# Indirect gathers of 128 rows in place of 125 in a two-layer graph network

## The chip, the cores and the metric

The kernel runs on one core of a Trainium2 chip. A core has four engines that compute, each with its own stream of instructions: TensorE (PE, matmuls; its weight loads are shown as PEld), VectorE (DVE), ScalarE (ACT) and GpSimd (POOL). SyncE (SP) only issues transfers here. The engines wait for each other on semaphores. Transfers run on 16 DMA engines; an indirect gather, which fetches rows whose numbers stand in a tile, is issued by POOL. The metric is the device time of one execution in microseconds (us).

## What is computed

A graph of 3125 nodes with 32 features each has 53125 edges (src, dst), sorted by dst. Two layers follow each other, each on the layer-normalised, rectified features, each added to x. Cut to what matters:

```python
h = jnp.maximum(_layernorm(x, axis=-1), 0.0)
x = x + _L0_gnn_ref(h, edge_index, edge_attr_4, edge_attr_32, ...)
h = jnp.maximum(_layernorm(x, axis=-1), 0.0)
x = x + _L1_gnn_ref(h, edge_index, ...)

# L0: one 8x8 weight set per edge and path from a small MLP of edge_feat;
#     messages from the rows s[src], v[src]; sums per dst
h = jax.nn.relu(edge_feat @ W1 + b1)
w = (h @ W2 + b2).reshape(e, 4, MUL, MUL)
s_e = s[src]
v_e = v[src]
out0 = jax.ops.segment_sum(m0, dst, num_segments=n)
# L1: two graph convolutions, each the mean of x[src] over the edges of a dst
summed = jax.ops.segment_sum(x[src], dst, num_segments=num_nodes)
return agg @ W_l + b + x @ W_r
```

## The kernel before

The edges are cut into 425 tiles of 125, five tiles to a group, 85 groups. All edge tiles have 125 partitions, one edge on each. As dst is sorted, the edges of a group fall into a window of 48 nodes; a one-hot matrix of dst per tile turns the sum over edges into a matmul, and DVE adds the 48 columns to an accumulator (acc or stack). The inputs are such that one pass over the groups is enough.

There are three loops over the edges, one after another, with a short stretch between them (layer norm, small matmuls, a store of the node table to HBM from which the next loop gathers).

**The edge loop** (layer 0; phase 0 in the code) goes over the 85 groups. ACT copies the five columns of source indices of a group from src_all into one of two tiles src_slot (L456). POOL issues five gathers, one per tile, each of 125 rows of 128 B from the table in HBM into gath, also two tiles (gather, L373). DVE takes dprod from it (factor_d, L876), ACT the factors z_av and z_sd (L498, L500). PE makes the edge weights (L629, L642), DVE multiplies and sums them into messages (L892 to L916), and PE sums these by window (L654). On DVE, factor_d of the next group stands between the products of a group (L892, L894, L898) and their sum (L908). POOL's gather for group n waits for its indices and for the readers of group n - 2.

**The two window loops** (the two convolutions of layer 1; phases 1 and 2) go over 17 units of five groups. Three groups of a unit (15 tiles) are not gathered: DVE writes one-hot matrices of source and destination (row_hot L1023, column_hot L1025), PE multiplies them into counts (count_group, L719), ACT copies the counts (L552, L554), and PE multiplies the node features by them (counted_window, L730). The other two groups of a unit are gathered: ACT copies their indices into pool_src (L532), POOL issues ten gathers per unit into pool_rows, two tiles of five (L404), and PE sums them by window (pooled_window, L743). DVE adds each window (L1003).

The order on each engine is that of the program text. Within a unit PE goes count_group, counted_window and pooled_window of the unit before, count_group, counted_window, count_group, counted_window, pooled_window. A gather adds 16 to its semaphore when it has landed; a group is there when five have.

In all there are 425 gathers in the edge loop and 2 x 170 in the window loops, 765.

Of the kernel before, what the change touches and what calls it, by code (L numbers as in the profile page):

```python
# [13 lines left out]
U32 = mybir.dt.uint32  # L14
ACT = mybir.ActivationFunctionType
# [3 lines left out]
NODES, EDGES, FEAT = 3125, 53125, 32  # L19
MUL = 8  # L20
# [5 lines left out]
TILE = 125  # L26
BLOCKS = NODES // TILE
TILES = EDGES // TILE
GROUP = 5
# [10 lines left out]
UNIT = 5  # L40
COUNTED, POOLED = (0, 1, 3), (2, 4)
# [29 lines left out]
def gnn(nc, x_in, src_in, dst_tiles_in, dst_groups_in, ef_t_in, sh_in, w1_in, b1_in, w2_in, si0_in, si1_in,  # L71
        sage1_in, sage1_b_in, sage2_in, sage2_b_in, const_in, columns_in, out):
    ctx = ExitStack()
    with ctx:
        def sb(name, shape, dt=F32):
            return ctx.enter_context(nc.sbuf_tensor(name, shape, dt))
# [24 lines left out]
        sage2_b = sb("sage2_b", [TILE, FEAT])  # L101

        src_all = sb("src_all", [TILE, TILES], U32)
        src_slot = [sb(f"src_slot{s}", [TILE, GROUP], U32) for s in range(2)]
        dst_raw = sb("dst_raw", [TILE, TILES], I32)
        dst_f = sb("dst_f", [TILE, TILES])
        dst_rel = sb("dst_rel", [TILE, TILES])
# [22 lines left out]
        inv = sb("inv", [TILE, BLOCKS])  # L130
        inv_deg = sb("inv_deg", [ROWS, NODES])

        gath = [sb(f"gath{s}", [TILE, GROUP, FEAT]) for s in range(2)]
        ef = [sb(f"ef{s}", [128, GEDGES]) for s in range(2)]
        hid = [sb(f"hid{s}", [128, GEDGES]) for s in range(2)]
        dprod = sb("dprod", [TILE, GROUP, 3, MUL])
        z_av = [sb(f"z_av{s}", [TILE, GROUP, FEAT]) for s in range(2)]
        z_sd = [sb(f"z_sd{s}", [TILE, GROUP, 2, MUL]) for s in range(2)]
# [7 lines left out]
        src_p = sb("src_p", [TILE, TILES])  # L146
        src_b = sb("src_b", [TILE, TILES])
        key = sb("key", [TILE, TILES])
        pool_src = [sb(f"pool_src{s}", [TILE, GROUP], U32) for s in range(2)]
        pool_rows = [sb(f"pool_rows{s}", [TILE, GROUP, FEAT]) for s in range(2)]  # L150
        pool_hot = [sb(f"pool_hot{s}", [TILE, GROUP, WINDOW]) for s in range(2)]
        parts = sb("parts", [TILE, BLOCKS, 128], BF16)
        row_hot = sb("row_hot", [TILE, COUNTED_TILES, 128], BF16)
# [15 lines left out]
        pooled_ps = psum[:FEAT, 7, 0:WINDOW]  # L169
# [39 lines left out]
        src_copied = sem("src_copied")  # L209
# [3 lines left out]
        factors_ready = sem("factors_ready")  # L213
# [127 lines left out]
        @block.gpsimd  # L341
        def _(pool):
            gps = nc.gpsimd

            gps.memset(eps[:, :], EPS).then_inc(eps_ready, 1)
            gps.memset(si[:, :], 0.0).then_inc(si_zeroed, 1)
            gps.memset(ones[:, :], 1.0)
            gps.memset(w1[:, :], 0.0)
            gps.memset(ef[0][:, :], 0.0)
            gps.memset(ef[1][:, :], 0.0)  # L350
            gps.memset(sage2[:, :], 0.0)
            gps.memset(w2[:, :], 0.0).then_inc(zeroed, 1)
            gps.memset(h1_t[:, :], 0.0)
            for s in range(2):
                gps.memset(msg[s][:, :, DEG:ROWS], 1.0)
                gps.memset(hid[s][:, :], 1.0)
            gps.memset(acc[:, :], 0.0).then_inc(filled, 1)
            gps.memset(stack[:, :], 0.0)
            gps.memset(parts[:, :, ROWS:128], 0.0)
            gps.memset(row_hot[:, :, TILE:128], 0.0).then_inc(sage_filled, 1)  # L360
            n_pass = passes(pool)

            def gather(group):

                i, n, s, use, _, third = group(0)
                pool.wait_ge(src_copied, n + 1)
                if third:
                    pool.wait_ge(d_read, n - 1)
                    pool.wait_ge(factors_ready, n - 1)
                pool.wait_ge(table_in[0], 16)  # L370
                pool.nop(nofuse=True)
                for t in range(GROUP):
                    pool.indirect_dma_start(  # L373
                        out=gath[s][:, t, :], out_offset=None, in_=tables[0],
                        in_offset=bass.IndirectOffsetOnAxis(ap=src_slot[s][:, t:t + 1], axis=0),
                    ).then_inc(gathered[s], 16)

            def end(group, j):
                pool.wait_ge(added[0], (j + 1) * GROUPS)

            over_groups(pool, n_pass, nothing, gather, end)

            for ph in (1, 2):

                high, mid, low = (parts[:, :, k * FEAT:(k + 1) * FEAT] for k in range(PARTS))
                pool.wait_ge(h_ready[1] if ph == 1 else y_ready, 1)
                gps.tensor_copy(high, h[:, :, :]).then_inc(parts_step, 1)
                pool.wait_ge(parts_step, (ph - 1) * 3 + 1)
                gps.tensor_tensor(xc[:, :, :], h[:, :, :], high, ALU.subtract).then_inc(parts_step, 1)
                pool.wait_ge(parts_step, (ph - 1) * 3 + 2)  # L390
                gps.tensor_copy(mid, xc[:, :, :]).then_inc(parts_step, 1)
                pool.wait_ge(parts_step, (ph - 1) * 3 + 3)
                gps.tensor_tensor(low, xc[:, :, :], mid, ALU.subtract).then_inc(parts_ready[ph - 1], 1)

                def unit(u, n, k, last, ph=ph):

                    for s, q in enumerate(POOLED):
                        pool.wait_ge(pool_src_ready[ph - 1][s], n + 1)
                        if k:
                            pool.wait_ge(summed[ph], turn(n - 1, q))  # L400
                        pool.wait_ge(table_in[ph], 16)
                        pool.nop(nofuse=True)
                        for t in range(GROUP):
                            pool.indirect_dma_start(  # L404
                                out=pool_rows[s][:, t, :], out_offset=None, in_=tables[ph],
                                in_offset=bass.IndirectOffsetOnAxis(ap=pool_src[s][:, t:t + 1], axis=0),
                            ).then_inc(pool_in[ph - 1][s], 16)

                def end(j, n, ph=ph):
                    pool.wait_ge(added[ph], n * UNIT)  # L410

                over_units(pool, n_pass, nothing, unit, end)

        @block.scalar
        def _(act):
# [35 lines left out]
            def copy_src(group):  # L451

                i, n, s, use, _, third = group
                if third:
                    act.wait_ge(gathered[s], use * (16 * GROUP))
                nc.scalar.copy(src_slot[s][:, :], src_all[:, bass.ds(i * GROUP, GROUP)]).then_inc(src_copied, 1)  # L456

            def relu(group):

# [31 lines left out]
            def factors(group):  # L491

                i, n, s, use, _, third = group
                act.wait_ge(gathered[s], (use + 1) * (16 * GROUP))
                if third:
                    act.wait_ge(weights_read, n - 1)
                for t in range(GROUP):
                    nc.scalar.activation(z_av[s][:, t, :], gath[s][:, t, :], ACT.Copy,  # L498
                                         scale=sh_all[:, bass.ds(i * GROUP + t, 1), 0])
                nc.scalar.copy(z_sd[s][:, :, 0, :], gath[s][:, :, 0:MUL]).then_inc(factors_ready, 1)  # L500

            def ahead(group):

# [23 lines left out]
            for ph in (1, 2):  # L527
                def copy_pool_src(u, n, s, k, ph=ph):

                    if k:  # L530
                        act.wait_ge(pool_in[ph - 1][s], n * (16 * GROUP))
                    nc.scalar.copy(pool_src[s][:, :], src_all[:, bass.ds((u * UNIT + POOLED[s]) * GROUP, GROUP)]  # L532
                                   ).then_inc(pool_src_ready[ph - 1][s], 1)

                def pool_one_hot(u, n, s, k, ph=ph):
# [41 lines left out]
                if ph == 1:  # L577

                    for k, a in enumerate(range(0, NODES, CHUNK)):
                        w = min(CHUNK, NODES - a)  # L580
                        act.wait_ge(sage1_summed, k + 1)
                        last = nc.scalar.activation(h1_t[0:HID1, a:a + w], psum[:HID1, k, 0:w], ACT.Relu,
                                                    bias=sage1_b[:, 0:1])
# [8 lines left out]
        def _(pe):  # L592
# [28 lines left out]
            for ph in range(3):  # L621
# [85 lines left out]
                else:  # L707
# [27 lines left out]
                    def pooled_window(n, s, first, ph=ph):  # L735

                        pe.wait_ge(pool_hot_ready[ph - 1], n * 2 + (s + 1))
                        pe.wait_ge(pool_in[ph - 1][s], (n + 1) * (16 * GROUP))
                        if not first:

                            pe.wait_ge(added[ph], turn(n, POOLED[0]) if s else turn(n - 1, POOLED[1]))
                        for t in range(GROUP):
                            last = nc.tensor.matmul(pooled_ps, pool_rows[s][:, t, :], pool_hot[s][:, t, :],  # L743
                                                    start=(t == 0), stop=(t == GROUP - 1))
                        last.then_inc(summed[ph], 1)

# [37 lines left out]
        def _(dve):  # L784
            vec = nc.vector
# [85 lines left out]
            def factor_d(group):  # L871

                i, n, s, use, _, _ = group
                shc = shc_all[:, bass.ds(i * GROUP, GROUP), :]
                dve.wait_ge(gathered[s], (use + 1) * (16 * GROUP))
                vec.tensor_tensor(dprod[:, :, :, :], gath[s][:, :, MUL:FEAT].rearrange("p t (m i) -> p t m i", m=3),  # L876
                                  shc.unsqueeze(3).to_broadcast([TILE, GROUP, 3, MUL]), ALU.mult).then_inc(d_read, 1)

            def sum_factor_d(group):
# [246 lines left out]
```

## Time and profile before

| what | value |
|---|---|
| median of 3 runs | 1300.75 us (1298.85 to 1302.65) |
| span of the profiled execution, first to last instruction | 1303.3 us |
| DVE busy | 1003.0 us, 77% |
| POOL busy | 962.0 us, 74% |
| PE busy | 958.4 us, 74% |
| ACT busy | 582.2 us, 45% |
| DMA engines, mean | 20 GB/s |

The profile shows one execution. Its own time is given as its span only; the span is 2.5 us above the median of the runs. Busy counts the time that an engine works on instructions; the time in which it issues, branches or waits for a semaphore is not in it. A gather is shown on POOL for the time that POOL itself works on it; the transfer comes after. The row of a group of instructions gives, behind the first bar, busy time and the mean of one in ns, and behind the second the idle time of the engine right ahead of them, and what ended it ("issue" is a gap in which the engine waited for nothing that the profile shows).

### The profile page before, as it was taken

How to read it: one execution, taken by the hardware profiler on the slowest of the kernel's cores; microseconds unless marked ns; L12 is line 12 of the kernel's file. 1: busy time of each engine (PE TensorE's matmuls, PEld its weight loads, DVE VectorE, ACT ScalarE, POOL GpSimd, SP SyncE). 2: the span in 40 equal slices, each digit the busy share in tenths (PEclk: the TensorE clock that was granted, in tenths of full speed). 3: DMA queues.
4: the chain of work that ended last, by engine and by line, in shares of the span. 5: the costliest groups of instructions: out<-in, count | busy, mean ns of one | idle time of the engine just before them, and what ended most of it. 6: DMA issues, size and time to landing. Idle time of an engine off the chain costs nothing.

```text
span 1303.3 us, 26906 instructions
## 1 busy us (share of the span) xinstructions
PE 958.4 (74%) x7016; PEld 637.4 (49%) x7016; DVE 1003.0 (77%) x1995; ACT 582.2 (45%) x1980; POOL 962.0 (74%) x794
## 2 busy tenths in 40 slices
PE   2676767777777767777786787777777588778774
PEld 1454545545554545555465454444545255455443
DVE  6588888888888888888887968676753977777762
ACT  2444554554445455445441444444442254445441
POOL 4878787878788787878752688788782678888873
PEclk9788898888878888888875889999987698999997
DMA  2111111111111111111101111111110011111111
GB/s 95 22 21 21 23 22 21 24 21 21 21 24 21 21 24 21 21 21 24 21 12 28 32 12 11 11 11 11 11 12 4 19 13 11 11 11 11 11 11 19
DMA packets 31117, 25.48 MB, mean 20 GB/s; under 512 B 23045, under 2 KB 23488, under 8 KB 30996
## 3 DMA queue, kind: packets, MB, share of 16 engines
q0 software_dynamic: 24480, 13.13, 9.6%
q1 hardware_dynamic: 5452, 10.30, 3.0%
q10 hardware_dynamic: 1160, 1.74, 0.5%
q8 instruction: 12, 0.20, 0.1%
q14 instruction: 13, 0.11, 0.0%
HBM read 22.67 MB, written 1.61 MB: 19 GB/s over the span
## 4 chain that ended last, share of the span: by engine, by line
PE 15%; POOL 13%; issue 12%; DMA 12%; DVE 5%; ACT 1%; DVEq 1%; POOLq 0%; ACTq 0%
POOL pool_rows L404 11%; DMA pool_rows<-table,pool_src 9%; PE psum L719 6%; PE psum L743 3%; POOL gath L373 3%; DMA gath<-table,src_slot 2%; DVE column_hot L1025 2%; PE psum L730 1%; PE psum L654 1%; PE psum L629 1%; PE psum L775 1%; PE psum L678 1%; DVE row_hot L1023 1%; PE psum L611 1%; PE psum L771 1%
## 5 line engine op out<-in xcount | busy, mean ns | idle before, releaser
L373 POOL DMA_INDIRECT gath<-table,src_slot x425 | 516.1, 1214 | 146.8 <-issue 112.9
L404 POOL DMA_INDIRECT pool_rows<-table,pool_src x340 | 422.6, 1243 | 119.2 <-issue 94.5
L719 PE MATMUL psum<-column_hot,row_hot 125*128 125x432 bf16 x1530 | 315.0, 362 | 18.5 <-DVE column_hot L1025 12.3
L1025 DVE TENSOR_SCALAR column_hot<-columns,key 125x1200 bf16<-125x1200 int16 x510 | 307.6, 603 | 0.0
L908 DVE TENSOR_REDUCE msg<-prod 125x240 f32<-125x1920 f32 x85 | 306.6, 3607 | 0.1
L1023 DVE TENSOR_SCALAR row_hot<-columns,src_p 125x125 bf16<-125x125 int16 x510 | 184.9, 363 | 119.1 <-PE psum L719 118.8
L642 PE MATMUL psum<-w,hid 128*125 128x256 f32 x850 | 252.5, 453 | 1.2 <-DVE prod L898 1.2
L654 PE MATMUL psum<-hot,msg 125*96 125x48 f32 x850 | 104.4, 277 | 164.4 <-DVE msg L916 162.6
L719 PEld LDWEIGHTS psum<-column_hot,row_hot 125*128 125x128 bf16 x1530 | 152.5, 105 | 148.0 <-issue 35.7
L465 ACT ACTIVATE hid<-psum,b 64x500 f32<-64x500 f32 (+1 forms) x170 | 78.7, 511 | 314.0 <-PE psum L629 314.0
L642 PEld LDWEIGHTS psum<-w,hid 128*125 128x125 f32 x850 | 185.7, 228 | 53.7 <-issue 17.7
L654 PEld LDWEIGHTS psum<-hot,msg 125*96 125x96 f32 x850 | 93.8, 190 | 195.5 <-DVE msg L916 194.9
L471 ACT ACTIVATE distance<-const,dst_rel 125x48 f32<-125x48 f32 x765 | 189.2, 326 | 0.5
L629 PE MATMUL psum<-ef,w 128*64 128x500 f32 (+1 forms) x340 | 141.8, 554 | 3.2 <-ACT h_t L442 2.2
L552 ACT CAST counts<-psum 128x432 f16<-128x432 f32 x102 | 52.9, 519 | 158.8 <-PE psum L719 158.3
L743 PE MATMUL psum<-pool_hot,pool_rows 125*32 125x48 f32 x680 | 45.9, 220 | 95.1 <-DMA pool_rows<-table,pool_src 95.1
L498 ACT ACTIVATE z_av<-gath,sh_all 125x32 f32<-125x32 f32 x425 | 98.9, 311 | 11.5 <-DMA gath<-table,src_slot 11.0
L730 PEld LDWEIGHTS psum<-counts,parts 125*128 125x128 bf16 x2550 | 78.7, 96 | 40.8 <-DVE stack L1003 16.4
L730 PE MATMUL psum<-counts,parts 125*128 125x48 f16 x2550 | 82.0, 184 | 22.0 <-DVE stack L1003 12.1
L876 DVE TENSOR_TENSOR dprod<-gath,shc_all 125x120 f32<-125x120 f32 x85 | 24.3, 285 | 94.9 <-DMA gath<-table,src_slot 94.9
L894 DVE TENSOR_TENSOR prod<-psum,z_av 125x960 f32<-125x960 f32 x85 | 97.2, 1144 | 0.0
L629 PEld LDWEIGHTS psum<-ef,w 128*64 128x64 f32 x340 | 48.0, 163 | 77.0 <-issue 70.6
(109 smaller groups left out, 640.2 us busy)
## 6 DMA issues: line engine op xcount, KB each, us to landing
gath<-table,src_slot POOLq DMA_INDIRECT x425, 2.7
ef<-in_ef_t_dram SPq DMA_DIRECT2D x85, 78.1 KB, 2.0
pool_rows<-table,pool_src POOLq DMA_INDIRECT x340, 2.7
table<-h ACTq DMA_DIRECT2D x3, 390.6 KB
inv_deg<-inv_row SPq DMA_DIRECT2D x1, 1171.9 KB, 7.2
sh_all<-in_sh_dram SPq DMA_DIRECT2D x1, 830.1 KB
x<-in_x_dram SPq DMA_DIRECT2D x1, 390.6 KB
out_dram<-h ACTq DMA_DIRECT2D x1, 390.6 KB
```

The source lines that it names most:

```text
L373: pool.indirect_dma_start(out=gath[s][:, t, :], out_offset=None, in_=tables[0], in_offset=bass.IndirectOffsetOnAxis(ap=src_slot[s][:, t:t ...
L404: pool.indirect_dma_start(out=pool_rows[s][:, t, :], out_offset=None, in_=tables[ph], in_offset=bass.IndirectOffsetOnAxis(ap=pool_src[s][: ...
L471: last = nc.scalar.activation(to[:, t, :], iota[:TILE, :], ACT.Abs, bias=dst_rel[:, bass.ds(i * GROUP + t, 1)])
L498: nc.scalar.activation(z_av[s][:, t, :], gath[s][:, t, :], ACT.Copy, scale=sh_all[:, bass.ds(i * GROUP + t, 1), 0])
L629: last = nc.tensor.matmul(ps, w1[:, :], ef[s][:, a:z], start=True, stop=True)
L642: last = nc.tensor.matmul(weights_ps[s][:, t, :], hid[s][:, t * TILE:(t + 1) * TILE], w2[:, :], start=True, stop=True)
L654: last = nc.tensor.matmul(window_ps, msg[s][:, t, :], hot[s][:, t, :], start=(t == 0), stop=(t == GROUP - 1))
L719: last = nc.tensor.matmul(counts_ps[c][:, i, 0:z - a], row_hot[:, e, :], column_hot[:, e, a:z], start=(t == 0), stop=(t == GROUP - 1))
L730: last = nc.tensor.matmul(counted_ps, parts[:, b, :], counts[c][:TILE, b * WINDOW:(b + 1) * WINDOW], start=(b == 0), stop=(b == BLOCKS - 1))
L908: vec.tensor_reduce(msg[s][:, :, 0:SUMS].rearrange("p t (c o) -> p t c o", c=PATHS), prod[:, :, :, :, :].rearrange("p t c i o -> p t c o i ...
L1023: vec.tensor_scalar(row_hot[:, e, 0:TILE], columns[:TILE, 0:TILE], src_p[:, bass.ds(tile, 1)], None, ALU.is_equal)
L1025: vec.tensor_scalar(column_hot[:, e, :], columns[:TILE, :], key[:, bass.ds(tile, 1)], None, ALU.is_equal).then_inc(edges_hot[ph - 1], 1)
```

## The change

Every tile of the gathers gets 128 partitions in place of 125: the two index tiles of each kind (src_slot, pool_src) and the two row tiles of each kind (gath, pool_rows). The gathers at L373 and L404 take whole tiles, so that each of the 765 fetches 128 rows. POOL writes zero into all four index tiles once, among the memsets at the start; ACT's copies of the indices write partitions 0 to 124, so that partitions 125 to 127 keep index zero and fetch row 0 of the table. All readers of gath and pool_rows take partitions 0 to 124. The instructions of the other engines and the order on every engine are the same; POOL has four more memsets.

```diff
-        src_slot = [sb(f"src_slot{s}", [TILE, GROUP], U32) for s in range(2)]
+        src_slot = [sb(f"src_slot{s}", [128, GROUP], U32) for s in range(2)]
...
-        gath = [sb(f"gath{s}", [TILE, GROUP, FEAT]) for s in range(2)]
+        gath = [sb(f"gath{s}", [128, GROUP, FEAT]) for s in range(2)]
...
-        pool_src = [sb(f"pool_src{s}", [TILE, GROUP], U32) for s in range(2)]
-        pool_rows = [sb(f"pool_rows{s}", [TILE, GROUP, FEAT]) for s in range(2)]
+        pool_src = [sb(f"pool_src{s}", [128, GROUP], U32) for s in range(2)]
+        pool_rows = [sb(f"pool_rows{s}", [128, GROUP, FEAT]) for s in range(2)]
...
             for s in range(2):
+                gps.memset(src_slot[s][:, :], 0)
+                gps.memset(pool_src[s][:, :], 0)
                 gps.memset(msg[s][:, :, DEG:ROWS], 1.0)
...
-                nc.scalar.copy(src_slot[s][:, :], src_all[:, bass.ds(i * GROUP, GROUP)]).then_inc(src_copied, 1)
+                nc.scalar.copy(src_slot[s][0:TILE, :], src_all[:, bass.ds(i * GROUP, GROUP)]).then_inc(src_copied, 1)
...
-                    nc.scalar.activation(z_av[s][:, t, :], gath[s][:, t, :], ACT.Copy,
+                    nc.scalar.activation(z_av[s][:, t, :], gath[s][0:TILE, t, :], ACT.Copy,
...
-                            last = nc.tensor.matmul(pooled_ps, pool_rows[s][:, t, :], pool_hot[s][:, t, :],
+                            last = nc.tensor.matmul(pooled_ps, pool_rows[s][0:TILE, t, :], pool_hot[s][:, t, :],
```

The copies into pool_src (L532) and z_sd (L500) and the product dprod (L876) are cut to 0:TILE in the same way.

## Rows read from the trace of the kernel before

**Rows 1.** The page's head: span, and each engine's busy time and share.
```profile
span 1303.3 us, 26906 instructions
...
PE 958.4 (74%) x7016; PEld 637.4 (49%) x7016; DVE 1003.0 (77%) x1995; ACT 582.2 (45%) x1980; POOL 962.0 (74%) x794
```

**Rows 2.** Busy time by stretch: the edge loop and the two window loops.
```profile
core 0: us, PE busy (x) PEld busy (x) DVE busy (x) ACT busy (x) POOL busy (x), PEclk, DMA share, GB/s
39.20:677.40 638.20, 472.63 (x2002) 319.46 (x2000) 544.27 (x668) 315.37 (x1258) 508.75 (x420) 0.84 0.15 22
715.80:985.70 269.90, 210.36 (x2370) 132.27 (x2368) 191.27 (x591) 121.69 (x339) 212.74 (x170) 0.90 0.12 15
1017.00:1285.70 268.70, 206.27 (x2370) 130.88 (x2370) 193.72 (x596) 121.65 (x339) 209.82 (x170) 0.92 0.11 11
```

**Rows 3.** Groups of instructions: the gathers of the edge loop and the window loops.
```profile
L373 POOL DMA_INDIRECT gath<-table,src_slot x425 | 516.1, 1214 | 146.8 <-issue 112.9 <-ACT src_slot L456 34.0
L404 POOL DMA_INDIRECT pool_rows<-table,pool_src x340 | 422.6, 1243 | 119.2 <-issue 94.5 <-PE psum L743 14.0 <-ACT pool_src L532 10.7
```

**Rows 4.** Who waited for whom: us in total, times, longest us.
```profile
PE psum L654 <- DVE msg L916: 162.6, 66, 7.4
...
PE psum L743 <- DMA pool_rows<-table,pool_src: 95.1, 46, 5.6
DVE dprod L876 <- DMA gath<-table,src_slot: 94.9, 85, 7.3
...
POOL pool_rows L404 <- PE psum L743: 14.0, 9, 5.9
...
POOL pool_rows L404 <- ACT pool_src L532: 10.7, 21, 2.3
```

**Rows 5.** Timeline of POOL in the edge loop: start, duration, idle before.
```profile
303.78 1.21 POOL L373 DMA_INDIRECT gath<-table,src_slot  x1 [0.31 <-issue]
...
309.85 1.21 POOL L373 DMA_INDIRECT gath<-table,src_slot  x1 [0.30 <-issue]
```

**Rows 6.** Timeline of DVE in the same stretch.
```profile
310.73 0.81 DVE L898 TENSOR_TENSOR prod<-psum,z_sd 125x640 f32<-125x640 f32 x1
312.74 0.28 DVE L876 TENSOR_TENSOR dprod<-gath,shc_all 125x120 f32<-125x120 f32 x1 [1.21 <-DMA gath<-table,src_slot]
```

**Rows 7.** Transfers: the gathers' queue (packets, MB, share); issue to landing, us.
```profile
q0 software_dynamic: 24480, 13.13, 9.6%
...
gath<-table,src_slot POOLq DMA_INDIRECT x425, 2.7
```

**Rows 8.** Timelines of POOL and DVE in the first window loop.
```profile
861.03 1.21 POOL L404 DMA_INDIRECT pool_rows<-table,pool_src  x1 [0.30 <-issue]
...
861.62 0.62 DVE L1023 TENSOR_SCALAR row_hot<-columns,src_p 125x125 bf16<-125x125 int16 x1
...
863.80 0.26 DVE L1023 TENSOR_SCALAR row_hot<-columns,src_p 125x125 bf16<-125x125 int16 x1 [1.26 <-PE psum L719]
```

**Rows 9.** Timeline of PE, same loop, and the clock of two stretches (PEclk).
```profile
846.90 0.66 PE L743 MATMUL psum<-pool_hot,pool_rows 125*32 125x48 f32 x10 [3.19 <-DMA pool_rows<-table,pool_src]
847.49 4.29 PE L719 MATMUL psum<-column_hot,row_hot 125*128 125x432 bf16 x15
...
852.25 2.70 PE L719 MATMUL psum<-column_hot,row_hot 125*128 125x432 bf16 x15
...
847.50:849.50 2.00, 2.00 (x8) 0.91 (x8) 0.68 (x3) 1.27 (x5) 1.70 (x2) 0.50 0.15 17
852.25:854.95 2.70, 2.70 (x29) 1.63 (x25) 2.70 (x9) 1.06 (x3) 2.09 (x3) 1.00 0.12 13
```

**Rows 10.** Groups of instructions: the matmuls of count_group.
```profile
L719 PE MATMUL psum<-column_hot,row_hot 125*128 125x432 bf16 x1530 | 315.0, 362 | 18.5 <-DVE column_hot L1025 12.3 <-ACT counts L554 4.5 <-ACT counts L552 1.1
```

**Rows 11.** Timeline of POOL at the start: the last memset, the first gather.
```profile
12.69 0.18 POOL L360 MEMSET row_hot<- 125x45 bf16 x1
...
30.36 1.37 POOL L373 DMA_INDIRECT gath<-table,src_slot  x1 [17.50 <-ACT src_slot L456]
```

More of the change, by code:

```diff
@@ L497, in factors @@
                 for t in range(GROUP):
-                    nc.scalar.activation(z_av[s][:, t, :], gath[s][:, t, :], ACT.Copy,
+                    nc.scalar.activation(z_av[s][:, t, :], gath[s][0:TILE, t, :], ACT.Copy,
                                          scale=sh_all[:, bass.ds(i * GROUP + t, 1), 0])
-                nc.scalar.copy(z_sd[s][:, :, 0, :], gath[s][:, :, 0:MUL]).then_inc(factors_ready, 1)
+                nc.scalar.copy(z_sd[s][:, :, 0, :], gath[s][0:TILE, :, 0:MUL]).then_inc(factors_ready, 1)
             def ahead(group):
@@ L531, in copy_pool_src @@
                         act.wait_ge(pool_in[ph - 1][s], n * (16 * GROUP))
-                    nc.scalar.copy(pool_src[s][:, :], src_all[:, bass.ds((u * UNIT + POOLED[s]) * GROUP, GROUP)]
+                    nc.scalar.copy(pool_src[s][0:TILE, :], src_all[:, bass.ds((u * UNIT + POOLED[s]) * GROUP, GROUP)]
                                    ).then_inc(pool_src_ready[ph - 1][s], 1)
@@ L875, in factor_d @@
                 dve.wait_ge(gathered[s], (use + 1) * (16 * GROUP))
-                vec.tensor_tensor(dprod[:, :, :, :], gath[s][:, :, MUL:FEAT].rearrange("p t (m i) -> p t m i", m=3),
+                vec.tensor_tensor(dprod[:, :, :, :], gath[s][0:TILE, :, MUL:FEAT].rearrange("p t (m i) -> p t m i", m=3),
                                   shc.unsqueeze(3).to_broadcast([TILE, GROUP, 3, MUL]), ALU.mult).then_inc(d_read, 1)
```

## The prediction

> **What bounds the kernel now.** I read the busy shares first, then the three loops apart, then who waits in each. By the shares no engine is full: DVE is busy for 77% of the span, POOL and PE for 74% [rows 1]. But the three loops fill 638.2 + 269.9 + 268.7 = 1176.8 of the 1303.3 us [rows 2], and in each of them POOL is close to full once the gap in front of each of its gathers is counted. One gather takes 1.214 us on POOL in the edge loop and 1.243 us in the two window loops [rows 3], and the next one starts 0.30 us after its end, with nothing to wait for ("issue") [rows 5].
>
> Edge loop: the window from the first to the last of the 85 uses of a gathered group holds 84 groups, so 638.2 / 84 = 7.60 us per group. Five gathers make 5 x (1.214 + 0.304) = 7.59 us. POOL sets the pace. The reader sees it in one group: the gathers that start at 303.78 and follow without a stop until 309.85 feed the dprod at 312.74, and DVE, done with its last product at 310.73 + 0.81 = 311.54, sat idle for 1.21 us until they landed [rows 5, 6]. DVE waits there in all 85 groups, 94.9 us in sum [rows 4].
>
> Window loops: 17 units each with ten gathers, so 340 gathers. POOL is busy with them for 422.6 us and idle in front of them for 119.2 us, of which 94.5 us are the 0.30 us gaps [rows 3]; without about 3 us ahead of the first ones that is 15.8 us per unit. Waits on ACT or PE are 10.7 and 14.0 us of it [rows 4], so POOL sets this pace too. The engine that waits is PE: 95.1 us in 46 places, for pool_rows [rows 4].
>
> So each microsecond that a gather costs POOL less is a microsecond off the path, 765 times, until DVE (edge loop) or PE (window loops) becomes the later one.
>
> **The change: the gathers.** Each gather has 128 rows in place of 125, 2.4% more. What matters is how 125 rows are dealt out. The gather queue carried 24480 packets, 13.13 MB [rows 7]: per gather 32 packets, two for each of 16 DMA engines, and 17163 B. The rows are 125 x 128 B = 16000 B. The rest fits one layout: five engines take 25 rows each, the other eleven are given 25 small entries of 4 B as well (1100 B), and all sixteen write a 4 B completion: 16000 + 1100 + 64 = 17164 B. So POOL seems to write 16 x 25 = 400 entries for 125 rows. 128 rows go evenly into 16 x 8, and 128 entries would do: 8 steps in place of 25.
> The Trainium skill, page "DMA: Bandwidth & Descriptors", section "Why a DMA increments its semaphore by 16 and not by 1", has this as a rule: the number of engines is the largest one up to 16 that divides the slowest dimension, and its example for 128 partitions is 16. By that rule 125 gives five engines, and the 17163 B above agree; that 128 gives sixteen, no run here shows yet.
>
> What a step costs has no row of its own, since all 765 gathers have one shape. The bounds: if all of the 1.21 us went with the steps, 8 / 25 of it would be left, 0.39 us; if it went with the rows, it would be 1.21 x 128 / 125 = 1.24 us. Between them lies what DVE shows. In the window loops the small one-hot row_hot takes 0.26 us, but the one that starts at 861.62 took 0.62 us and ended at 862.24, which is where the gather of 861.03 ended (861.03 + 1.21) [rows 8]; from 860 to 871 us this happens three times, each time with the end at the end of a gather. So in the last part of a gather POOL holds something that DVE needs, for at least 0.62 - 0.26 = 0.36 us and at most 0.62 us. I take this part for the writing of the entries, the work that goes with the steps. It would shrink to 8 / 25 and save 17 / 25 of 0.36 to 0.62 us, 0.24 to 0.42 us. I take the middle, 0.33 us: a gather of 0.88 us in the edge loop.
>
> Edge loop: 425 x 0.33 = 140 us on POOL. DVE allows less: of its 94.9 us of waiting the first 7.3 us stand ahead of the first group, which leaves 87.6 us, 1.04 us per group; a gather that is 0.21 us shorter takes all of it. Then DVE is late next, at 7.60 - 1.04 = 6.56 us per group. Ahead of the first group another 5 x 0.33 = 1.6 us go. Sum 89 us. PE keeps up there: it waits 162.6 us for DVE's messages as it is [rows 4].
>
> Window loops: 340 x 0.33 = 112 us on POOL, 3.3 us per unit. PE without its wait for pool_rows needs 15.8 - 95.1 / 34 = 13.0 us per unit, POOL then 12.5. PE is late next, and the saving ends at about 95 us; it takes 0.28 us per gather to reach it. At 0.24 us it is 82 us, and still POOL.
>
> **The change: the rest.** Four memsets of 128 x 5 are put on POOL among the others; POOL ends these at 12.69 + 0.18 us and then has nothing to do for 17.50 us until the first indices [rows 11], so they cost nothing unless ACT's first copy came 17 us earlier. The copies of indices and all readers still take 125 partitions, with the same instructions. The three extra rows add 3 x 128 B to 16000; a transfer has about 1.5 us from the end of POOL's part to its landing (2.7 - 1.21) [rows 3, 7], and with 8 instead of 25 rows on an engine it should not grow. Each shorter hold also frees DVE, but DVE isn't late in the window loops.
>
> Sum: 89 + 95 = 184 us. The span of the profiled execution is 1303.3 us [rows 1], 0.2% above the median of the runs, 1300.75; no time outside it is shown. 1303.3 - 184 = 1119 us, and 1117 us on the scale of the median. With 0.24 us per gather it is 1129 us.
> On the same page, section "Latency and other measured facts", the Trainium skill gives about 1 us for the software's part ahead of the first byte. An estimate from that figure: a gather of 1.0 us would save 89 us in the edge loop and 0.21 x 340 = 71 us in the others, and the time would be 1141 us; no row here shows it.
>
> **The rivals.** (a) **PE also gets faster.** Behind a wait of 3.19 us for pool_rows, 15 matmuls of L719 took 4.29 us, with a granted clock of 0.50 (the lower of the two levels, 1.2 GHz); the 15 at 852.25, with no wait ahead, took 2.70 us at 1.00 [rows 9]. All 102 such groups take 315.0 us [rows 10], 40 us more than 102 x 2.70. If these 40 us (1.2 per unit) go with the waits, and a gather gets 0.40 us shorter, so that POOL isn't in the way at 13.0 - 1.2 = 11.8 us per unit, the time is 1117 - 40 = 1077 us. For it: the slow groups do follow waits. Against it: with 0.33 us POOL holds PE up again at 12.5.
> (b) **Half the price.** The hold of DVE may begin with something that doesn't go with the steps (ringing the engines, say). With 0.11 us saved per gather, 47 + 37 = 84 us go and the time is 1217 us; POOL bounds all loops still.
> (c) **Rows count, not steps: slower.** If POOL works off 128 rows one by one, a gather costs 2.4% more, 0.029 us and 0.030 us. As POOL sets all three paces, 425 x 0.029 + 340 x 0.030 = 22.5 us come on top: 1323 us. It decides from 0.005 us more per gather on (4 us in all). For it: the only thing that the program text says is that there are three more rows. Against it: the 1163 B per gather that aren't rows.
> (d) **It does nothing.** POOL's 1.21 us is a fixed cost, whatever the layout: 1301 us. For it: nearly every gather shown takes the same 1.21 us [rows 5]. Against it: all have one shape, so that says little, and POOL's hold of DVE looks like work.
>
> **How the numbers follow.** Forecast, both savings at or near their ends: 0.55, 1117 us, on its own 1095 to 1140. (a) 0.14, 1077 us. (b) 0.16, 1217 us. (c) 0.10, 1323 us. (d) 0.05, 1301 us. The range leaves out (c) and (d), 0.15, and reaches from (a) with a little room to (b): 1070 to 1220 us. Runs of this kernel spread by 0.3%, which is about what a measurement can tell from no change. Faster by over 0.3%: 0.85; within 0.3%: 0.05; slower by over 0.3%: 0.10.
>
> **What would show it.** In the changed kernel's trace: the gather queue still with 24480 packets but 128 x 128 + 64 = 16448 B per gather, 12.58 MB; the mean gather at 0.79 to 0.97 us with the same 0.30 us gap; row_hot held by some 0.1 us in place of 0.36; dprod's wait for gath near zero and 6.6 us per group; pooled_window's wait for pool_rows far below 95 us and 13 us per unit. A gather of 1.24 us would make (c) right, a gather that is short while the groups stay at 7.6 us would mean that POOL didn't set the pace. It would be wrong most easily in the price of a step.

## The result: 1186.57 us, the edge loop as forecast, the window loops not

The changed kernel takes 1186.57 us (median of 4 runs, 1183.3 to 1190.92) beside 1301.51 us for the kernel before: the ratio is 0.911, 95% interval 0.909 to 0.913. The forecast was 1117 us, its range 1070 to 1220 us. The profiled execution took 1183.3 us, its span is 1181.4 us, 121.9 us shorter than before. The page's head and the gathers' queue:

```profile
span 1181.4 us, 26910 instructions
...
PE 906.6 (77%) x7016; PEld 603.0 (51%) x7016; DVE 953.2 (81%) x1995; ACT 576.1 (49%) x1980; POOL 822.9 (70%) x798
...
q0 software_dynamic: 24480, 12.58, 7.1%
```

POOL is busy for 139 us less than in [rows 1], DVE for 50 us less. The queue carries as many packets as in [rows 7] and 12.58 MB, to the last digit the 16448 B per gather of the forecast: the rows now lie on sixteen engines, and no small entries go along. (All line numbers behind L356 are two higher than before.) The three loops, columns as in [rows 2], the second and third from the first gather's start to the last one's end:

```profile
37.80:580.30 542.50, 421.86 (x2001) 285.31 (x2000) 537.65 (x668) 313.99 (x1264) 396.26 (x419) 0.92 0.13 25
619.48:884.70 265.22, 213.88 (x2370) 133.75 (x2368) 171.09 (x591) 119.27 (x339) 208.34 (x170) 0.89 0.09 15
916.44:1163.88 247.44, 201.80 (x2370) 129.16 (x2370) 171.13 (x596) 120.62 (x339) 188.64 (x170) 0.93 0.08 12
```

Against [rows 2] the edge loop is 638.2 - 542.5 = 95.7 us shorter, and its first group comes 1.4 us earlier. The two window loops together are only 269.9 + 268.7 - 265.2 - 247.4 = 26 us shorter. They had been worth as much as the edge loop in the forecast.

The gathers, as groups of instructions, answer to [rows 3]:

```profile
L375 POOL DMA_INDIRECT gath<-table,src_slot x425 | 402.2, 946 | 162.1 <-issue 122.4 <-ACT src_slot L458 39.7
L406 POOL DMA_INDIRECT pool_rows<-table,pool_src x340 | 397.0, 1168 | 118.9 <-issue 97.5 <-PE psum L745 14.5 <-ACT pool_src L534 6.9
```

In the edge loop a gather costs 0.946 us in place of 1.214. In the window loops the same gather costs 1.168 us on the mean, though the median of these 340 is 0.945 and the longest is 4.71: some of them are held. The waits, as in [rows 4]:

```profile
DVE row_hot L1025 <- PE psum L721: 131.7, 87, 5.4
...
PE psum L745 <- DMA pool_rows<-table,pool_src: 74.5, 36, 4.5
...
DVE dprod L878 <- DMA gath<-table,src_slot: 8.8, 2, 6.2
```

DVE's wait for gath has gone from 94.9 us in 85 places to 8.8 us in 2. PE's wait for pool_rows has only gone from 95.1 to 74.5 us. In the edge loop DVE is now late: it is busy for 537.65 of the 542.50 us. The timeline shows it too (start, duration):

```profile
308.73 0.81 DVE L900 TENSOR_TENSOR prod<-psum,z_sd 125x640 f32<-125x640 f32 x1
309.46 0.26 DVE L878 TENSOR_TENSOR dprod<-gath,shc_all 125x120 f32<-125x120 f32 x1
```

dprod starts 0.08 us before the end of the product ahead of it (308.73 + 0.81 = 309.54). Where it had to wait, as in [rows 6], that overlap was lost too. So the group takes 542.5 / 84 = 6.46 us, not the 6.56 us that the waits alone gave.

What holds the gathers of the window loops shows in the timelines of POOL, DVE and PE in the first of them:

```profile
690.11 2.84 POOL L406 DMA_INDIRECT pool_rows<-table,pool_src  x1 [0.30 <-issue]
693.25 0.94 POOL L406 DMA_INDIRECT pool_rows<-table,pool_src  x1 [0.30 <-issue]
```

```profile
687.08 0.25 DVE L1025 TENSOR_SCALAR row_hot<-columns,src_p 125x125 bf16<-125x125 int16 x1
...
692.31 0.51 DVE L1027 TENSOR_SCALAR column_hot<-columns,key 125x1200 bf16<-125x1200 int16 x1
696.68 0.26 DVE L1025 TENSOR_SCALAR row_hot<-columns,src_p 125x125 bf16<-125x125 int16 x1 [3.85 <-PE psum L721]
```

```profile
694.56 0.61 PE L745 MATMUL psum<-pool_hot,pool_rows 125*32 125x48 f32 x10 [2.53 <-DMA pool_rows<-table,pool_src]
```

From 687.08 to 692.31 + 0.51 = 692.82 us DVE's operations follow each other without a gap, each starting before the one ahead ends; this run began at 686.35. The gather that starts in the middle of it takes 2.84 us and ends at 692.95, 0.13 us after DVE. The next one, with DVE waiting, takes 0.94 us. Two gathers of this group were held (the one before took 2.27 us), so its rows were late by 3.2 us, and PE waited for them for 2.53 us.

But a run of DVE doesn't hold every gather, nor always to its end. The gather of 2.27 us ended in the middle of the run, and the one of 622.11 went through another run (618.58 to 637.07) in its ordinary time:

```profile
687.54 2.27 POOL L406 DMA_INDIRECT pool_rows<-table,pool_src  x1 [0.30 <-issue]
622.11 0.94 POOL L406 DMA_INDIRECT pool_rows<-table,pool_src  x1 [0.30 <-issue]
```

```profile
689.61 0.24 DVE L1025 TENSOR_SCALAR row_hot<-columns,src_p 125x125 bf16<-125x125 int16 x1
689.78 0.51 DVE L1027 TENSOR_SCALAR column_hot<-columns,key 125x1200 bf16<-125x1200 int16 x1
622.70 0.38 DVE L1025 TENSOR_SCALAR row_hot<-columns,src_p 125x125 bf16<-125x125 int16 x1
```

The first gather ended at 687.54 + 2.27 = 689.81, while both of the operations shown for it were running. At the end of the second, 623.05, it was DVE that was held: row_hot took 0.38 in place of 0.24 to 0.26 us, until 623.08 (the forecast had some 0.1 us for this hold). In all, 150 gathers of the two loops start in such a run with 0.95 us or more of it left; 94 of them take at most 1.15 us, and 36 take over 2 us, which are all that do. Of these 36, 14 end 0.12 to 0.13 us after the run, 7 end 0.82 to 0.83 us after it, and 15 while it still goes on. So every long hold stands in a run of DVE, but a run is not enough to make one.

### The profile page after: what moved, and what is told of

It is laid out like the page before. It is cut to its first block, busy times and chain, and to the rows that moved or that the text cites. A ratio compares the mean times of both kernels' runs of the same rounds, so it can differ in the third digit from the quotient of the medians.

```text
span 1181.4 us, 26910 instructions
## 1 busy us (share of the span) xinstructions
PE 906.6 (77%) x7016; PEld 603.0 (51%) x7016; DVE 953.2 (81%) x1995; ACT 576.1 (49%) x1980; POOL 822.9 (70%) x798
## 3 DMA queue, kind: packets, MB, share of 16 engines
q0 software_dynamic: 24480, 12.58, 7.1%
## 4 chain that ended last, share of the span: by engine, by line
issue 31%; DVE 23%; PE 17%; POOL 11%; DMA 11%; DVEq 6%; ACT 1%; POOLq 0%; ACTq 0%; SPq 0%
POOL pool_rows L406 10%; DMA pool_rows<-table,pool_src 9%; PE psum L721 7%; DVE prod L896 5%; DVE prod L900 5%; DVEq L866 4%; PE psum L745 3%; DVE prod L894 2%; DVE column_hot L1027 2%; PE psum L732 2%; DVE z_sd L884 1%; DVE msg L918 1%; PE psum L777 1%; PE psum L680 1%; DVE acc L871 1%
## 5 line engine op out<-in xcount | busy, mean ns | idle before, releaser
L375 POOL DMA_INDIRECT gath<-table,src_slot x425 | 402.2, 946 | 162.1 <-issue 122.4
L406 POOL DMA_INDIRECT pool_rows<-table,pool_src x340 | 397.0, 1168 | 118.9 <-issue 97.5
L721 PE MATMUL psum<-column_hot,row_hot 125*128 125x432 bf16 x1530 | 315.0, 362 | 17.8 <-DVE column_hot L1027 12.0
L1027 DVE TENSOR_SCALAR column_hot<-columns,key 125x1200 bf16<-125x1200 int16 x510 | 267.8, 525 | 0.0
L1025 DVE TENSOR_SCALAR row_hot<-columns,src_p 125x125 bf16<-125x125 int16 x510 | 137.0, 269 | 132.7 <-PE psum L721 131.7
L644 PE MATMUL psum<-w,hid 128*125 128x256 f32 x850 | 222.5, 412 | 0.0
L656 PE MATMUL psum<-hot,msg 125*96 125x48 f32 x850 | 94.9, 261 | 120.6 <-DVE msg L918 120.4
L644 PEld LDWEIGHTS psum<-w,hid 128*125 128x125 f32 x850 | 164.5, 202 | 41.3 <-issue 14.2
L656 PEld LDWEIGHTS psum<-hot,msg 125*96 125x96 f32 x850 | 84.1, 174 | 153.9 <-DVE msg L918 153.7
L631 PE MATMUL psum<-ef,w 128*64 128x500 f32 (+1 forms) x340 | 128.4, 509 | 3.1 <-ACT h_t L444 2.1
L745 PE MATMUL psum<-pool_hot,pool_rows 125*32 125x48 f32 x680 | 45.4, 219 | 75.2 <-DMA pool_rows<-table,pool_src 74.5
L500 ACT ACTIVATE z_av<-gath,sh_all 125x32 f32<-125x32 f32 x425 | 98.6, 312 | 6.2 <-DMA gath<-table,src_slot 6.2
L556 ACT CAST counts<-psum 128x768 f16<-128x768 f32 x102 | 82.1, 805 | 0.0
```

The costliest lines, as they stand in the source:

```text
L375: pool.indirect_dma_start(out=gath[s][:, t, :], out_offset=None, in_=tables[0], in_offset=bass.IndirectOffsetOnAxis(ap=src_slot[s][:, t:t ...
L406: pool.indirect_dma_start(out=pool_rows[s][:, t, :], out_offset=None, in_=tables[ph], in_offset=bass.IndirectOffsetOnAxis(ap=pool_src[s][: ...
L631: last = nc.tensor.matmul(ps, w1[:, :], ef[s][:, a:z], start=True, stop=True)
L644: last = nc.tensor.matmul(weights_ps[s][:, t, :], hid[s][:, t * TILE:(t + 1) * TILE], w2[:, :], start=True, stop=True)
L656: last = nc.tensor.matmul(window_ps, msg[s][:, t, :], hot[s][:, t, :], start=(t == 0), stop=(t == GROUP - 1))
L721: last = nc.tensor.matmul(counts_ps[c][:, i, 0:z - a], row_hot[:, e, :], column_hot[:, e, a:z], start=(t == 0), stop=(t == GROUP - 1))
```

## The experiments

The two theories behind the window loops: **P**, a gather can't be finished while DVE's one-hot operations follow each other without a gap (as worded this is too strong, as the counts above show; what is left to test is that such runs can hold a gather, and that gaps end it); **Q**, the loops are held by the order of ACT's copies and PE's waits, and the long gathers are a symptom. The price of a gather was tested first.

**126 and 127 rows.** All four tiles get 126, or 127, partitions:

```diff
-        gath = [sb(f"gath{s}", [128, GROUP, FEAT]) for s in range(2)]
+        gath = [sb(f"gath{s}", [126, GROUP, FEAT]) for s in range(2)]
...
```

> 126 rows per gather, one padding row. Theory A (POOL's time goes with the steps, rows divided by the largest number of engines up to 16 that divides them): 126 = 14 x 9, 9 steps. A line through 25 steps at 1.212 us and 8 steps at 0.944 us (15.8 ns per step, 0.818 us fixed) gives 0.96 us per gather in the edge loop, and the queue carries 126 x 128 + 2 x 9 x 4 + 64 = 16264 B per gather, 12.44 MB; time about as with 128 rows, 1187 us. Theory B (128 is special because the tile fills all partitions): 1.2 us per gather as with 125, time 1300 us.

> 127 rows per gather, two padding rows; 127 is prime. Theory A: one engine, 127 steps, 0.818 + 127 x 0.0158 = 2.8 us per gather; POOL bounds all loops, 765 x (2.8 + 0.3) = 2380 us and about 2500 us in all; with the landing of 127 rows on one engine on top. Theory B: between 1.2 (125 rows) and 0.94 us (128), time under 1310 us.

Measured: 1196.58 us with 126 rows, 2324.8 us with 127 (one run each). The queue and the gathers of the edge loop (min / median / max in ns), first with 126, then with 127 rows:

```profile
q0 software_dynamic: 24480, 12.44, 6.0%
...
L375 POOL DMA_INDIRECT gath<-table,src_slot x425: 995/999/1155, 30.3 to 592.2; - x142
```

```profile
q0 software_dynamic: 61200, 18.31, 39.2%
...
L375 POOL DMA_INDIRECT gath<-table,src_slot x425: 2544/2548/2704, 30.4 to 1243.7; - x142
```

Theory A holds, B falls: one row less than 128 costs 1.6 us per gather. Between 25 steps (1.212 us) and 127 steps (2.548 us) lie 13.1 ns per step, with 0.885 us fixed; for 9 steps this gives 1.003 us, and 0.999 us was measured. For the 8 steps of 128 rows it gives 0.990 us, where 0.944 us was measured: the case in which all sixteen engines have rows is another 0.05 us cheaper; why isn't shown. The entries for engines without rows show in the bytes: with one engine busy, 127 x 128 + 15 x 127 x 4 + 64 = 23940 B per gather, 18.31 MB.

With 127 rows the hold of DVE has grown too, in the timelines of POOL and DVE:

```profile
1498.85 2.55 POOL L406 DMA_INDIRECT pool_rows<-table,pool_src  x1 [0.30 <-issue]
```

```profile
1499.44 1.98 DVE L1025 TENSOR_SCALAR row_hot<-columns,src_p 125x125 bf16<-125x125 int16 x1
1499.60 2.12 DVE L1027 TENSOR_SCALAR column_hot<-columns,key 125x1200 bf16<-125x1200 int16 x1
1501.64 0.29 DVE L1025 TENSOR_SCALAR row_hot<-columns,src_p 125x125 bf16<-125x125 int16 x1
```

row_hot, 0.26 us by itself, lasts until 1501.42, which is the gather's end (1501.40), so it was held for 1.72 us; 127 x 13.1 ns are 1.66 us. In [rows 8] it was 0.36 us; 25 x 13.1 ns are 0.33 us. The hold is the part that goes with the steps, as the forecast took it.

**Each loop by itself.** Tiles of 125 partitions go back into the window loops (first) or the edge loop (second):

```diff
-        pool_rows = [sb(f"pool_rows{s}", [128, GROUP, FEAT]) for s in range(2)]
+        pool_rows = [sb(f"pool_rows{s}", [TILE, GROUP, FEAT]) for s in range(2)]
...
-        gath = [sb(f"gath{s}", [128, GROUP, FEAT]) for s in range(2)]
+        gath = [sb(f"gath{s}", [TILE, GROUP, FEAT]) for s in range(2)]
```

> 128 rows in the edge loop alone, 125 in the window loops. If the two parts add up as the two traces show them (638.2 to 542.5 us there), the saving is 96 us: 1205 us, gathers of 0.94 us in the edge loop and 1.24 us mean in the window loops. If the window loops' own saving depends on what happens earlier (clock, state), it lands elsewhere.

> 128 rows in the window loops alone, 125 in the edge loop. If the two parts add up, the saving is 26 us: 1275 us, with some gathers of 1.3 to 4.7 us in the window loops (mean 1.17 us) though the median is 0.94. As first predicted it would have been 95 us: 1206 us.

Measured: 1204.49 us, ratio 0.926 (0.924 to 0.927), and 1272.46 us, ratio 0.975 (0.971 to 0.980). The gathers of the window loops, with the edge loop changed alone, then with the window loops changed alone:

```profile
L406 POOL DMA_INDIRECT pool_rows<-table,pool_src x340 | 417.3, 1227 | 119.1 <-issue 89.6
```

```profile
L406 POOL DMA_INDIRECT pool_rows<-table,pool_src x340 | 395.5, 1163 | 118.9 <-issue 97.2
```

So the run with the edge loop changed is 97 us faster and the one with the window loops changed 29 us. The sum, 126 us, is 11 us more than both together gave. The traces show where it lies: in each run the loops left at 125 rows came out about 5 us shorter as well, with gathers of 1.203 in place of 1.214 us (edge loop) and 1.227 in place of 1.243 us (window loops). Why isn't shown. The window loops fall short by themselves, with the edge loop as it was.

**Less work for DVE.** column_hot is cut to its first 125 columns, and the rest is set to zero once on POOL:

```diff
+            gps.memset(column_hot[:, :, TILE:COUNTS], 0.0)
             gps.memset(row_hot[:, :, TILE:128], 0.0).then_inc(sage_filled, 1)
...
-                            vec.tensor_scalar(column_hot[:, e, :], columns[:TILE, :],
+                            vec.tensor_scalar(column_hot[:, e, 0:TILE], columns[:TILE, 0:TILE],
```

> The changed kernel, but column_hot writes the first 125 of its 1200 columns only; the others are zero from the start, so the counts of most nodes are left out. PE's, ACT's and POOL's instructions stay the same; DVE needs about 0.35 us per tile in place of 0.61 us, less than PE's 0.54 us, so it has to wait for PE between tiles and leaves gaps. Theory P (gathers are held by DVE's one-hot operations without a gap): no gather over 1.3 us, and the window loops go at the pace of PE or POOL, 13.0 or 12.5 us per unit in place of 15.1: about 1186 - 70 = 1116 us. Theory Q (ACT's copies and PE's order set the pace): about 1187 us.

Measured: 1109.11 us, ratio 0.852 (0.851 to 0.854). The first gather starts at 41.54 us in place of 30.21, because of the long memset; an estimate without that is 1109 - 11 = 1098 us. The groups of instructions (line numbers one higher than in the changed kernel) and the two window loops (columns as in [rows 2]; the stretches run on 3.7 and 3.4 us past the last gather):

```profile
L407 POOL DMA_INDIRECT pool_rows<-table,pool_src x340 | 321.7, 946 | 107.7 <-issue 101.5 <-ACT pool_src L535 5.6 <-PE psum L746 0.6
...
L722 PE MATMUL psum<-column_hot,row_hot 125*128 125x432 bf16 x1530 | 282.2, 336 | 11.0 <-DVE column_hot L1028 11.0
```

```profile
633.90:850.00 216.10, 189.75 (x2380) 124.40 (x2378) 119.24 (x594) 121.78 (x339) 160.82 (x170) 0.99 0.10 18
877.60:1095.00 217.40, 190.58 (x2381) 125.15 (x2381) 117.88 (x598) 121.81 (x339) 160.84 (x170) 0.98 0.08 13
```

PE's, ACT's and POOL's instructions in the loops are the same as in the changed kernel, and no gather is held: 0.946 us on the mean, as in the edge loop, and 1.12 at most. Of POOL's row, 75.3 us are gone from the gathers themselves (397.0 to 321.7), 13.9 us from its waits on PE and 1.3 us from those on ACT; that the gathers have the most speaks against Q. From the first gather's start to the last one's end the loops take 212.3 and 213.8 us, 86.5 us less than with the change alone. That is 12.5 us per unit, what ten gathers take: 10 x (0.946 + 0.30). PE doesn't hold them at 13.0 us as forecast: with fewer waits its clock is 0.98 to 0.99, and count_group's matmuls take 282.2 in place of 315.0 us. That is the mechanism of rival (a). DVE's operations are shorter here as well as further apart, so this run can't tell which of the two frees the gathers; the next ones change the gaps alone.

**Gaps on DVE.** The same work as in the changed kernel, but DVE waits for its own column_hot at some tiles, so that its operations don't overlap there:

```diff
                                               ).then_inc(edges_hot[ph - 1], 1)
+                            if e < COUNTED_TILES - 1:
+                                dve.wait_ge(edges_hot[ph - 1], counted + (e + 1))
```

The versions differ in the condition: every tile as shown; every third, `e % 3 == 2`, four waits per unit of 15 tiles; `e in (3, 7, 11)`; `e in (4, 9)`; `e == 7`.

> The changed kernel, and DVE waits after each column_hot of the window loops for its own result, so that its one-hot operations no longer overlap and leave a gap. Theory P (POOL can't finish a gather while DVE's one-hot operations follow each other without a gap): no gather over 1.3 us is left, mean 0.95 us, POOL needs 12.5 us per unit and PE 13; the window loops go from 15.1 to about 13 us per unit, 34 x 2 = 68 us less: about 1120 us. Theory Q (the long gathers are a symptom, the loops are held by the order of ACT's copies and PE's waits): DVE only gets slower by about 0.14 us per tile, the time stays at 1187 us or rises.

> The same wait after every third tile only. Theory P: a burst without a gap is at most three tiles, about 1.9 us, so a gather is held for at most about that, some gathers of 1.3 to 2 us are left; 1120 to 1150 us, at a lower price for DVE than with every tile. Theory Q: 1187 us.

> The changed kernel with three waits per unit, after tiles 3, 7 and 11: a search for a better place. Theory P says bursts of at most four tiles and one wait less than in the version with four: few gathers over 1.3 us, less waiting of PE for DVE's sums; if both prices follow the number of waits, 1130 to 1145 us. If where the waits stand matters more than how many there are, as one wait after tile 7 (1144 us) against two after tiles 4 and 9 (1159 us) suggests, it may come out up to 1160 us.

> The changed kernel with DVE's wait after tiles 4 and 9 of a unit only. A burst is at most five tiles, about 3.1 us, so a gather can be held for up to 3 us, but DVE pays for two waits in place of four, about 0.6 us less per unit. If DVE's cost is what keeps the version with four waits from 1117 us: 1120 to 1135 us; if the held gathers are: 1140 to 1165 us.

> The changed kernel with one wait per unit, after tile 7. Bursts of up to eight tiles, about 5 us, so gathers of up to 4 us are left. Theory P: between the kernel without a wait (1187 us) and the one with four (1140 us), 1150 to 1180 us.

| waits per unit, after tile | time, us | ratio to before (95%) | mean gather in the window loops, us | longest |
|---|---|---|---|---|
| none (the change) | 1186.57 | 0.911 (0.909 to 0.913) | 1.168 | 4.71 |
| one, 7 | 1143.94 | 0.879 (0.877 to 0.881) | 1.059 | 3.02 |
| two, 4 and 9 | 1159.46 | 0.894 (0.890 to 0.897) | 1.092 | 2.43 |
| three, 3, 7 and 11 | 1138.99 | 0.875 (0.873 to 0.876) | 1.029 | 1.75 |
| four, every third | 1139.66 | 0.877 (0.875 to 0.878) | 1.012 | 1.56 |
| 14, every tile | 1277.61 | 0.982 (0.980 to 0.984) | 1.027 | 1.36 |

The longest gather falls from row to row, as the longest possible run of DVE gets shorter. With the first five the time falls as the mean gather falls, from 76 us of holding (340 x 0.223 us, against the median's 0.945) down to 23 us; with three waits POOL's gathers take 340 x (1.168 - 1.029) = 47 us less, and the time is 47.6 us less. Adding waits doesn't make DVE faster, so what they gain they gain through POOL. Q falls; of P this much holds: runs of DVE hold gathers, and gaps shorten the hold. Three and four waits can't be told apart, and both beat the change by 47 us. One wait came out 6 us below its range, and that it is better than two was not expected: its longest gather is longer, but 16 take over 2 us, against 26. Where the waits stand counts; why these places differ stays open. The expectation for every tile was missed by 158 us, because I had put a wait at 0.14 us. What it cost shows in the waits of that version, and of the one with four:

```profile
PE psum L732 <- DVE stack L1005: 80.4, 33, 8.7
PE psum L732 <- DVE acc L1005: 79.4, 32, 8.6
DVE row_hot L1025 <- issue: 75.4, 28, 3.0
DVE row_hot L1025 <- DVE column_hot L1027: 42.8, 182, 0.2
```

```profile
PE psum L732 <- DVE stack L1005: 38.2, 38, 6.6
PE psum L732 <- DVE acc L1005: 37.4, 41, 6.6
```

DVE stands idle at the waits and loses the overlap of its operations; then PE waits for DVE's window sums, 160 us with 14 waits, 76 us with four, where the change alone had 17 us. DVE has become the late one.

**The same waits with 125 rows.** The control, with a wait after every tile and after every third:

> The kernel before (125 rows) with the wait after each column_hot. Theory P: its gathers were held little (mean 1.243 against 1.214 us, 340 x 0.029 = 10 us), so at most some 10 us are gained: 1290 to 1305 us. If the wait helps DVE, ACT or PE in some other way than by letting POOL in, it gains here as much as with 128 rows.

> The kernel before (125 rows) with DVE's wait after every third tile. Theory P: little is held here, so at most 10 us are gained and some may be lost by DVE: 1290 to 1310 us. If 1240 us came out, the waits would help by themselves, not by what they do for the shorter gathers.

Measured: 1402.34 us, ratio 1.079 (1.077 to 1.082), and 1304.27 us, ratio 1.003 (1.001 to 1.004). Four waits per unit gain nothing here, and with 128 rows they gain 47 us: so what they gain with 128 rows hangs on the shorter gathers. The first expectation (1290 to 1305 us) was missed for the same reason as above.

## Why the prediction came out as it did

- **POOL sets the pace of all three loops**: right. It held until DVE was late in the edge loop, and in the window loops PE still waited for the rows, 74.5 us in 36 places, mostly behind held gathers, as at 694.56.
- **400 entries for 125 rows, 128 for 128**: right, to the last digit shown of the queue's bytes for 126, 127 and 128 rows.
- **0.33 us saved per gather**: the right mechanism, 0.27 us in size (1.214 - 0.946), inside the stated 0.24 to 0.42. The middle of the two bounds was too high; the lower one, 17/25 of the 0.36 us that DVE was seen held, was nearly right, since 17 steps at 13.1 ns are 0.22 us, and the 0.05 us by which 128 rows lie under that line make up the rest.
- **Edge loop, 89 us**: 97 us (95.7 and 1.4). DVE is late next, as said; the waits understated it by the overlap of two operations, 0.1 us per group.
- **Window loops, "the saving ends at about 95 us"**: this step failed; 26 us. The sum priced each gather at what it costs alone. The forecast had read in [rows 8] that POOL and DVE exclude each other there, but only in one direction, POOL holding DVE. In the changed kernel DVE holds POOL as well, by up to 4.71 - 0.945 = 3.8 us per gather: the mean gather is 1.168 us in place of the 0.945 of the median, 340 x 0.223 = 76 us. Where that is taken away, with the short column_hot, the loops do go at POOL's 12.5 us per unit.
- **PE late next at 13.0 us per unit**: wrong as well, but hidden behind the other. With the short column_hot PE waits less, its clock is 0.98 to 0.99, and 12.5 us are reached. At 13.0 PE had been priced with the low clock that [rows 9] show behind its waits.
- **"DVE isn't late in the window loops"**: right for the change, but it isn't DVE's lateness that counts there: it is when it runs without a gap, for there it can hold a gather.
- **The four memsets cost nothing**: right, the first gather starts at 30.21 us in place of 30.36.
- **Rivals**: (c), rows count, and (d), a fixed cost, fell with the gather of 0.946 us, and again with 126 and 127 rows. (a), a faster PE, didn't come with the change: the matmuls of count_group take 315.0 us, as before. (b), half the price (its 0.11 us is in fact a third of 0.33), gave 1217 us for another reason than the one that came true. The chances were on the right side; the forecast's own range, 1095 to 1140 us, was not. That 1186.57 us lies in the whole range is luck: the room up to 1220 us was left for a smaller price, not for held gathers.

The rule that bears on the failed step is one of the Trainium skill, page "SBUF — State Buffer", section "SBUF: two separate sides": DVE in some of its modes and GpSimd share a pair of ports that one of them locks, and transfers issued from GpSimd can't have their descriptors written meanwhile; its part "A bandwidth-pool intuition that's wrong (but worth ruling out)" has the blocked transfer going on some 115 ns after DVE's end. The trace agrees at 692.95, with 0.13 us, and for 13 other gathers; for the 15 that end within a run it doesn't show this. By the same section of the Trainium skill whoever starts first has the lock for that instruction; here 36 gathers waited over several of DVE's overlapped instructions, for 1.2 to 3.8 us, and others got in between two of them, and the measurement decides. That the lock of this port pair is the cause is the account of the Trainium skill; the runs show that gathers and DVE's one-hot operations hold each other in both directions, and that gaps shorten the hold.

What decides who comes first wasn't tested. With 125 rows the gathers of the window loops were held little (1.243 against 1.214 us) and DVE was held instead; with 128 rows both happen. This is the open end of the account.

## What to carry to other kernels

An indirect gather was priced on POOL here by how its rows divide over sixteen engines: 0.944 us for 128 rows, 0.999 for 126, 1.212 for 125, 2.548 for 127. Look for a row count that divides well, and fill up with padding rows if need be; of the multiples of 16 only 128 was run. A cost that POOL and DVE take from each other has to be priced in both directions, before a time from one stretch is carried to another in which DVE is busy. If POOL operations get long beside runs of DVE operations without a gap, a few waits of DVE for its own result, where it has time to spare, can be worth more than they cost: three per unit gave 1138.99 us here, the fastest version with all of the work.

## What the runs showed that was not expected

- One row less, 127 in place of 128, doubles the kernel's time, as theory A alone had expected, and just under a third of the bytes in the gathers' queue are entries for engines that have no rows (15 x 127 x 4 of 23940 B).
- A gather of 0.94 us can take 4.71 us beside DVE's one-hot operations, and a one-hot operation of 0.26 us can take 1.98 us beside a gather of 127 rows.
- A wait of DVE for its own last result costs it 0.23 us of idle time in the timeline and the overlap of two operations on top; with 14 of them per unit the time is 91 us longer than that of the change without waits.
- It isn't only gathers. In the version with the short column_hot the long memset on POOL held an operation of DVE at the start of the kernel, 0.26 us in the changed kernel, for 11.77 us, until 0.06 us after the memset's end. That is what made the first gather late there:

```profile
12.83 13.87 POOL L362 MEMSET column_hot<- 125x16125 bf16 x1
14.99 11.77 DVE L804 TENSOR_SCALAR diag<-const,low_high 85x85 f32<-85x85 f32 x1
```
